# Layer normalisation of the expert and scan inputs moved from VectorE to GpSimd

## Chip, core and metric

The kernel runs on one core of a Trainium2 chip. The metric is device time in microseconds (us) for one launch. The time shown before the change is the median of three runs. Engines are called by their names: TensorE (PE, with its weight loads as PEld), VectorE (DVE), ScalarE (ACT), GpSimd (POOL) and SyncE (SP).

## Reference

The input X has the shape (8, 512, 128). Four residual blocks follow each other, each on the layer-normalised rows of x:

```
x = x + attention(layernorm(x))      # 8 batches of 512 rows, softmax, times a decay matrix
x = x + experts(layernorm(x))
x = x + scan(layernorm(x))
x = x + experts(layernorm(x))        # same weights as the second

layernorm(x) = (x - mean(x)) / sqrt(var(x) + 1e-5)          # over the 128 columns
experts(x): gates = top-8 of softmax(x @ router_w + router_b) over 64 experts, renormalised
            sum over 64 experts of gate * (silu(x @ w1[e] + b1[e]) @ w2[e] + b2[e])
            plus 2 shared experts without gates
scan(x):    u_t = B_w x_t + B_b;  state_t = tanh(state_{t-1} * exp(A) + u_t), 512 steps
            y = C_w state + C_b + D_w x + D_b
```

The arithmetic is float32. Where float32 products go through TensorE's faster form, an operand is split into a high part and a low part (the rest), and the products of the parts are added.

## The kernel before

`res` holds x in SBUF. Its rows are cut into eight chunks of 512 rows: a chunk c is one row tile of 128 positions for four batches, so every chunk has 128 partitions and 4 blocks of 128 columns. A *job* is one pass of the experts over one chunk. There are 16 jobs: one for each chunk and each of the two expert blocks. `JOBS` puts them in order: the first seven chunks of the first expert block, then second-block and first-block jobs in turn. A job has 20 *slots*, one for each group of 128 hidden units (4 shared, 16 routed). The whole program is one list of slots; every engine goes through it in the same order, and in each slot it does what is due for it there.

In a slot, TensorE makes the first product of hidden group j (three matmuls, L899 to L901) into one of three PSUM banks, and the second product of the group four slots earlier (L874, L875 and L880 for the ten split groups, L883 for the others). ScalarE applies silu (L566) and makes the high part hid_hi (L575). VectorE multiplies by the gates (L699), one slot behind silu. The low part hid_lo is made by GpSimd for seven groups of a job (L503) and by VectorE for three (L707).

Between these, tables of due slots place the other work. `PREPARE` (relative to the start of a job) places the preparation of its input and its gates: statistics and their aggregation on VectorE (L614, L620, L623), the power -1/2 that gives 1/sqrt(var + eps), called rstd, on GpSimd (L449), the normalisation of the four blocks into `xn` on VectorE in two pairs (L628, `apply0` and `apply2`), the transposes of `xn` by TensorE (L804), the copy and split of the result, the router's logits, and the routing instructions of VectorE (L745 to L782). `SCAN_IN` (relative to the end of a first-block job) places the same for the input of the scan, eight times, into `xns`: statistics at 8, aggregation at 9, the two pairs of the normalisation at 10 and 11, the transposes at 12, and the projection at 14.

The recurrence has 512 steps for each batch group; a step is one instruction of VectorE (u, L719) and a tanh of ScalarE (st, L579) of two columns. `steps_at` puts 8 steps in 3 slots, between the other instructions of those two engines. It runs from about 233 to 617 us.

Attention comes first (to about 135 us). Its own normalisation is on ScalarE. Two of the experts' inputs are prepared while it still runs.

`ln_step` and `rstd_ready` are semaphores: VectorE adds one to `ln_step` after the statistics, the aggregation, the addition of eps and the last normalisation, so four for each use; TensorE's transposes wait for all four. Each engine handles its instructions in program order, so an instruction that waits holds up all behind it on that engine.

Of the kernel before, what the change touches and what calls it, by code (L numbers as in the profile page):

```python
# [8 lines left out]
ALU = mybir.AluOpType  # L9
# [66 lines left out]
def job(half, c):  # L76
    return JOBS.index((half, c))
# [6 lines left out]
def end(half, c):  # L84
    return begin(half, c) + NH
# [16 lines left out]
def steps_at(s):  # L102
# [8 lines left out]


PREPARE = {
    "stats": -21, "aggregate": -20, "apply0": -18, "apply2": -17, "transpose": -14, "high": -12,
    "logits": -12, "low": -11, "maxima": -11, "replace": -10, "below_max": -10, "tanh": -9,
    "reciprocal": -8, "choose": -7, "scale": -5, "gateT": -3, "gate_parts": 3,
}
FINISH = {"evacuate": 5, "transpose": 7, "add": 7}
SCAN_IN = {"stats": 8, "aggregate": 9, "apply0": 10, "apply2": 11, "transpose": 12, "bu": 14}
SCAN_OUT = {"direct": 0, "product": 1, "add": 2}  # L120


def slot(task, what, c):
    if task in ("prepare1", "prepare2"):
        return begin(int(task[-1]) - 1, c) + PREPARE[what]
    if task in ("finish1", "finish2"):
        return end(int(task[-1]) - 1, c) + FINISH[what]
    if task == "scan_in":
        return end(0, c) + SCAN_IN[what]
    if task == "attend":  # L130
        return ATTEND_FIRST + ATTEND_SLOTS * c + ATTEND[what]
    return scan_out_slot(c) + SCAN_OUT[what]
# [44 lines left out]
def fills(bank, task, what, c):  # L177

    return FILLS[bank].index((slot(task, what, c), SIDE[bank].index((task, what)), c))
# [11 lines left out]
def program(nc, X, Wqk, Wv, ropes, Dtab, ident, W1, W2, B1, B2, SB2, RW, RB, Acol, BwT, Bb, Ck, CD, DwT,  # L191
            gates, out):
    ctx = ExitStack()
    with ctx:
        def sb(name, shape, dt=F32, within=ctx):
            return within.enter_context(nc.sbuf_tensor(name, shape, dt))

        def sem(name):
            return ctx.enter_context(nc.semaphore(name))
# [3 lines left out]
        hid_ps, y_ps, bu = ps[0:3], ps[3:5], ps[7]  # L203
# [29 lines left out]
        stats = [sb(f"stats{i}", [P, 4, 6]) for i in range(3)]  # L233
        mv = [sb(f"mv{i}", [P, 4, 2]) for i in range(3)]
        veps = [sb(f"veps{i}", [P, 4]) for i in range(3)]
        rstd = [sb(f"rstd{i}", [P, 4]) for i in range(3)]
        xn = sb("xn", [P, 4, D])
        xT = sb("xT", [P, 512])
        xns = sb("xns", [P, 4, D])
# [57 lines left out]
        ln_step = [sem("ln_step"), sem("scan_ln_step"), sem("attn_ln_step")]  # L297
        rstd_ready = [sem("rstd_ready"), sem("scan_rstd_ready"), sem("attn_rstd_ready")]
# [43 lines left out]
        def weight_group(g):  # L342
            return bass.ds(g * (NH * P // SPLITS), NH * P // SPLITS)
# [6 lines left out]
        def block_of(c):  # L350
            return res[:, c // 2, c % 2 * G:(c % 2 + 1) * G]
# [15 lines left out]
        def due(s, task, what):  # L367
            return [c for c in range(NC) if slot(task, what, c) == s]
# [71 lines left out]
        @block.gpsimd  # L440
        def _(pool):
            nc.gpsimd.memset(mhalf[:], -0.5)
            nc.gpsimd.memset(ones[:], 1.0)
            nc.gpsimd.memset(cd[:], 0.0)
            nc.gpsimd.memset(st[:, TI - 1, :, P - 1], 0.0).then_inc(consts_ready, 1)

            def inv_std(n, i=0):
                pool.wait_ge(ln_step[i], 4 * n + 3)
                nc.gpsimd.tensor_tensor(rstd[i][:], veps[i][:], mhalf[:], ALU.pow).then_inc(rstd_ready[i], 1)  # L449

            def rotated(b, i):
                dst = (qT, kT)[i]
                if b > 0:
                    pool.wait_ge(filled[1], fills(1, "attend", "score3", b - 1) + 1)
                for bank, what in ((4, "qk"[i]), (5, "qk"[i] + "_swapped")):
                    pool.wait_ge(emptied[bank], fills(bank, "attend", what, b) + 1)
                nc.gpsimd.tensor_tensor(dst[:], rot[:, 2 * i], rot[:, 2 * i + 1], ALU.add).then_inc(qk_ready, 1)

            pool.wait_ge(consts_ready, 1)

            def attend(s):
                for i in range(2):
                    for b in due(s, "attend", ("add_q", "add_k")[i]):
                        rotated(b, i)
                for b in due(s, "attend", "aggregate"):
                    inv_std(b, 2)
                for b in due(s, "attend", "split_low"):
                    if 1 <= b <= SPLITS:
                        group = weight_group(b - 1)
                        pool.wait_ge(split_hi, b)  # L470
                        nc.gpsimd.tensor_tensor(w1l[:, group], w1[:, group], w1h[:, group].bitcast(F32), ALU.subtract)
                        nc.gpsimd.tensor_tensor(w2l[:, group], w2[:, group], w2h[:, group].bitcast(F32),
                                                ALU.subtract).then_inc(split_lo, 1)

            def stages(s):
                attend(s)
                for i, task in enumerate(("prepare1", "prepare2")):
                    for c in due(s, task, "aggregate"):
                        inv_std(job(i, c))
                    for c in due(s, task, "high"):  # L480
                        q = job(i, c)
                        if q >= 2:
                            pool.wait_ge(hid_done, (q - 1) * NH)
                        pool.wait_ge(emptied[S0], fills(S0, task, "transpose", c) + 1)
                        nc.gpsimd.tensor_scalar(xh[q % 2][:], xT[:], 1.0, 0.0, ALU.mult, ALU.add).then_inc(xh_ready, 1)
                    for c in due(s, task, "gate_parts"):
                        q = job(i, c)
                        if q > 0:
                            pool.wait_ge(used, (q - 1) * NH + B2_AT + 1)
                        pool.wait_ge(gates_twice[q % 2], 16 * (q // 2 + 1))  # L490
                        nc.gpsimd.tensor_scalar(gate_hi[:], gateT[q % 2][:], 1.0, 0.0, ALU.mult, ALU.add).then_inc(gate_parts, 1)
                        pool.wait_ge(gate_parts, 2 * q + 1)
                        nc.gpsimd.tensor_tensor(gate_lo[:], gateT[q % 2][0:NE], gate_hi[0:NE].bitcast(F32),
                                                ALU.subtract).then_inc(gate_parts, 1)
                for c in due(s, "scan_in", "aggregate"):
                    inv_std(c, 1)

            def low_part(s):
                for q, j in behind(s, HI_LAG):
                    if j in LO_POOL:  # L500
                        n = q * NH + j
                        pool.wait_ge(hi_ready, nth(SPLIT, q, j))
                        nc.gpsimd.tensor_tensor(hid_lo[:, n % NPB], hid[:, n % NSB], hid_hi[:, n % NPB].bitcast(F32),  # L503
                                                ALU.subtract).then_inc(lo_pool, 1)

            slots(None, None, low_part, stages)
# [103 lines left out]
        @block.vector  # L610
        def _(dve):
            def ln_stats(n, x, i=0):
                for k in range(4):
                    last = nc.vector.bn_stats(stats[i][:, k], x[:, k])  # L614
                last.then_inc(ln_step[i], 1)

            def ln_aggregate(n, i=0):
# [3 lines left out]
                last.then_inc(ln_step[i], 1)  # L621
                dve.wait_ge(ln_step[i], 4 * n + 2)
                nc.vector.tensor_scalar(veps[i][:], mv[i][:, :, 1], EPS, None, ALU.add).then_inc(ln_step[i], 1)  # L623

            def ln_apply(n, x, y, blocks, i=0):
                dve.wait_ge(rstd_ready[i], n + 1)
                for k in blocks:
                    last = nc.vector.tensor_scalar(y[:, k], x[:, k], mv[i][:, k, 0:1], rstd[i][:, k:k + 1],  # L628
                                                   ALU.subtract, ALU.mult)
                if 3 in blocks:  # L630
                    last.then_inc(ln_step[i], 1)

            def attend(s):
                for i in range(TI):
# [89 lines left out]
            def stages(s):  # L724
# [5 lines left out]
                for i, task in enumerate(("prepare1", "prepare2")):  # L730
# [5 lines left out]
                        ln_stats(job(i, c), block_of(c))  # L736
                    for c in due(s, task, "aggregate"):
                        ln_aggregate(job(i, c))
                    for k in (0, 2):
                        for c in due(s, task, f"apply{k}"):  # L740
                            ln_apply(job(i, c), block_of(c), xn, (k, k + 1))
                    for c in due(s, task, "low"):
                        q = job(i, c)
                        dve.wait_ge(xh_ready, q + 1)
# [1 line left out]
                    for c in due(s, task, "maxima"):  # L746
# [6 lines left out]
                        for k in range(G):  # L753
                            last = nc.vector.max(top[:, k], lg[:, 0, k])
                        last.then_inc(route_step, 1)
                    for c in due(s, task, "replace"):
                        dve.wait_ge(route_step, job(i, c) * ROUTE + 1)
                        for k in range(G):
                            last = nc.vector.match_replace(lg[:, 1, k], top[:, k], lg[:, 0, k], LOWEST)
# [28 lines left out]
                    ln_stats(c, block_of(c), 1)  # L788
                for c in due(s, "scan_in", "aggregate"):
                    ln_aggregate(c, 1)  # L790
                for k in (0, 2):
                    for c in due(s, "scan_in", f"apply{k}"):
                        ln_apply(c, block_of(c), xns, (k, k + 1), 1)
                for c in due(s, "scan_in", "bu"):
                    dve.wait_ge(filled[S1], fills(S1, "scan_in", "bu", c) + 1)
                    nc.vector.tensor_scalar(bu_of(c), ps[S1][:, 0:P], bb[:], None, ALU.add).then_inc(emptied[S1], 1)
# [219 lines left out]
```

## Time and profile before

| | us |
|---|---|
| median of 3 runs | 750.05 (748.96 to 751.45) |
| profiled execution, its own time | 749.8 |
| its span, first to last instruction | 748.0 |
| TensorE busy | 688.4 |
| VectorE busy | 556.8 |
| ScalarE busy | 449.5 |
| GpSimd busy | 252.9 |

The span is what the trace covers; the execution's own time has 1.8 us more around it. Busy times are sums over the span. Matmuls are pipelined and their ends are modelled, so a busy TensorE is not one at its peak. Durations on GpSimd are rough. The mean granted clock of TensorE over the span is 0.991 of full speed.

### The profile page before, as it was taken

To read this page: it belongs to the slowest core of one execution; us is meant where nothing else is said; L and a number is where in the kernel's file an instruction comes from. 1 tells how busy PE (TensorE), PEld (TensorE's weight loads), DVE (VectorE), ACT (ScalarE), POOL (GpSimd) and SP (SyncE) were. 2 spreads that over 40 slices of the span, in tenths; PEclk is the share of its full clock that TensorE was granted. 3 is DMA by queue.
4 is the path that set the end of the run, shared out by engine and by line. 5 is a ranking of instruction groups with operands and counts; after the bars stand their busy time and mean duration, and the time that the engine had idled before them with its cause. 6 is when DMAs were issued, how large, how long until landed. Compare 5 with 4: busy or idle time off the path is not lost.

```text
span 748.0 us, 10293 instructions
## 1 busy us (share of the span) xinstructions
PE 688.4 (92%) x2952; PEld 461.4 (62%) x2952; DVE 556.8 (74%) x1731; ACT 449.5 (60%) x1193; POOL 252.9 (34%) x226
## 2 busy tenths in 40 slices
PE   2899998899999989899889899998989999999997
PEld 1566765667676656566556566565755557767674
DVE  2788887576878787879787877878787877676642
ACT  2354442456566667575767657666757674656563
POOL 1343521234352423233423333242323333334332
PEclk9999999899999999999999999999999999999999
DMA  9200000558291908182553729090927474558390
GB/s 317 64 1 1 1 1 2 128 112 187 60 216 37 219 4 198 40 178 62 125 115 91 149 57 197 15 225 6 205 46 163 91 152 102 129 125 191 86 226 18
DMA packets 50401, 81.18 MB, mean 109 GB/s; under 512 B 6053, under 2 KB 14761, under 8 KB 49961
## 3 DMA queue, kind: packets, MB, share of 16 engines
q1 hardware_dynamic: 50056, 79.02, 47.4%
q10 hardware_dynamic: 288, 1.51, 0.5%
q8 instruction: 23, 0.38, 0.2%
q14 instruction: 34, 0.27, 0.1%
HBM read 76.31 MB, written 4.19 MB: 108 GB/s over the span
## 4 chain that ended last, share of the span: by engine, by line
PE 49%; DVE 24%; ACT 15%; issue 7%; DMA 2%; POOL 1%; POOLq 0%; SPq 0%; DVEq 0%; ACTq 0%
PE bank L883 9%; DVE u L719 6%; ACT st L579 5%; ACT bank L566 5%; PE bank L899 5%; PE bank L804 5%; PE bank L900 5%; PE bank L901 5%; DVE hid L699 4%; PE bank L829 4%; PE bank L820 3%; PE bank L853 3%; DVE hid_lo L707 3%; PE bank L880 3%; PE bank L874 2%
## 5 line engine op out<-in xcount | busy, mean ns | idle before, releaser
L503 POOL TENSOR_TENSOR hid_lo<-hid,hid_hi 128x512 fp32r<-128x512 f32 x112 | 145.0, 1295 | 375.7 <-ACT hid_hi L575 375.7
L566 ACT ACTIVATE bank<-bank,b 128x512 f32<-128x512 f32 x256 | 167.0, 652 | 71.4 <-PE bank L901 69.9
L699 DVE TENSOR_TENSOR hid<-bank,spread 128x512 f32<-128x512 f32 x256 | 174.9, 684 | 45.5 <-ACT bank L566 40.3
L899 PE MATMUL bank<-xh,w1l 128*128 128x512 f32 x320 | 178.9, 559 | 3.7 <-DVE hid L699 3.5
L579 ACT ACTIVATE st<-u 128x2 f32<-128x2 f32 x512 | 104.1, 203 | 116.9 <-DVE u L719 115.6
L883 PE MATMUL bank<-hid,w 128*128 128x512 f32 x320 | 164.6, 596 | 0.0
L719 DVE SCALAR_TENSOR_TENSOR u<-st,aexp,bank 128x2 f32<-128x2 f32 x512 | 107.4, 210 | 74.1 <-ACT st L579 73.6
L900 PE MATMUL bank<-xl,w1h 128*128 128x512 f32 x320 | 126.9, 397 | 0.0
L901 PE MATMUL bank<-xh,w1h 128*128 128x512 f32 x320 | 126.7, 396 | 0.0
L575 ACT CAST hid_hi<-hid 128x512 fp32r<-128x512 f32 x160 | 97.3, 608 | 1.3 <-DVE hid L699 1.3
L899 PEld LDWEIGHTS bank<-xh,w1l 128*128 128x128 f32 x320 | 61.0, 191 | 44.4 <-DVE hid L699 19.5
L880 PE MATMUL bank<-hid_lo,w2h 128*128 128x512 f32 x160 | 69.0, 431 | 18.7 <-DVE hid_lo L707 12.3
L900 PEld LDWEIGHTS bank<-xl,w1h 128*128 128x128 f32 x320 | 61.2, 191 | 29.7 <-issue 25.0
L901 PEld LDWEIGHTS bank<-xh,w1h 128*128 128x128 f32 x320 | 60.6, 189 | 14.1
L883 PEld LDWEIGHTS bank<-hid,w 128*128 128x128 f32 x320 | 60.5, 189 | 14.3 <-issue 0.5
L874 PE MATMUL bank<-hid_hi,w2l 128*128 128x512 f32 x160 | 65.1, 407 | 0.1
L875 PE MATMUL bank<-hid_hi,w2h 128*128 128x512 f32 x160 | 63.0, 394 | 0.0
L880 PEld LDWEIGHTS bank<-hid_lo,w2h 128*128 128x128 f32 x160 | 30.1, 188 | 45.4 <-DVE hid_lo L707 21.7
L566 ACT ACTIVATE hid<-bank,b 128x512 f32<-128x512 f32 x64 | 43.2, 679 | 11.5 <-PE bank L901 11.2
L449 POOL TENSOR_TENSOR rstd<-veps,mhalf 128x4 f32<-128x4 f32 x32 | 32.4, 1014 | 51.0 <-DVE veps L623 50.1
L707 DVE TENSOR_TENSOR hid_lo<-hid,hid_hi 128x512 fp32r<-128x512 f32 x48 | 42.4, 883 | 9.0 <-ACT hid_hi L575 9.0
L829 PEld LDWEIGHTS bank<-v,pd 128*128 128x128 f32 x256 | 33.9, 198 | 9.6 <-issue 9.6
(99 smaller groups left out, 881.3 us busy)
## 6 DMA issues: line engine op xcount, KB each, us to landing
spread<-gates SPq DMA_DIRECT2D x256, 256.0 KB, 9.0
w<-W SPq DMA_DIRECT2D x2, 1280.0 KB, 8.8
res<-X SPq DMA_DIRECT2D x8, 256.0 KB, 7.0
gates<-gateT SPq DMA_DIRECT2D x16, 128.0 KB, 2.2
gateT<-gates SPq DMA_DIRECT2D x16, 128.0 KB, 6.0
out<-res SPq DMA_DIRECT2D x8, 256.0 KB, 8.1
rope<-ropes ACTq DMA_DIRECT2D x1, 1024.0 KB, 5.6
dtab<-Dtab ACTq DMA_DIRECT2D x1, 448.0 KB, 6.5
```

Source lines behind the costliest of these rows:

```text
L503: nc.gpsimd.tensor_tensor(hid_lo[:, n % NPB], hid[:, n % NSB], hid_hi[:, n % NPB].bitcast(F32), ALU.subtract).then_inc(lo_pool, 1)
L566: nc.scalar.activation(act_out, hid_ps[n % NHP][:], ACT.Silu, bias=b1[:, j:j + 1]).then_inc(silu_ready, 1)
L575: nc.scalar.copy(hid_hi[:, n % NPB], hid[:, n % NSB]).then_inc(hi_ready, 1)
L579: nc.scalar.activation(st[:, c, :, t], u[:], ACT.Tanh).then_inc(st_ready, 1)
L699: nc.vector.tensor_tensor(hid[:, n % NSB], hid_ps[n % NHP][:], spread[:, r // GC % NGB, r % GC], ALU.mult).then_inc(gated_ready, 1)
L719: nc.vector.scalar_tensor_tensor(u[:], before, aexp[:], drive, ALU.mult, ALU.add).then_inc(u_ready, 1)
L874: nc.tensor.matmul(y[:], w2l[:, cols], high, start=(j == 0), stop=False)
L880: nc.tensor.matmul(y[:], w2h[:, cols], low, start=False, stop=(j == NH - 1)).then_inc(used, 1)
L883: nc.tensor.matmul(y[:], w2[:, cols], hid[:, n % NSB], start=False, stop=(j == NH - 1)).then_inc(used, 1)
L899: nc.tensor.matmul(first[:], w1l[:, cols], xh[q % 2][:], start=True, stop=False)
L900: nc.tensor.matmul(first[:], w1h[:, cols], xl[q % 2][:], start=False, stop=False)
L901: nc.tensor.matmul(first[:], w1h[:, cols], xh[q % 2][:], start=False, stop=True).then_inc(hid_done, 1)
```

## The change

VectorE no longer normalises `xn` and `xns`. GpSimd does it, four instructions right behind its power, in the slot of the aggregation. The entries `apply0` and `apply2` leave both tables; the other entries stay where they are. VectorE's statistics of these two kinds wait, from their second use on, until the normalisation before has added its one to `ln_step`. The attention's normalisation is not touched.

```diff
 PREPARE = {
-    "stats": -21, "aggregate": -20, "apply0": -18, "apply2": -17, "transpose": -14, "high": -12,
+    "stats": -21, "aggregate": -20, "transpose": -14, "high": -12,
...
-SCAN_IN = {"stats": 8, "aggregate": 9, "apply0": 10, "apply2": 11, "transpose": 12, "bu": 14}
+SCAN_IN = {"stats": 8, "aggregate": 9, "transpose": 12, "bu": 14}
...
         @block.gpsimd
+            def ln_apply(n, x, y, i=0):
+                for k in range(4):
+                    if k == 0:
+                        pool.wait_ge(rstd_ready[i], n + 1)
+                    last = nc.gpsimd.tensor_scalar(y[:, k], x[:, k], mv[i][:, k, 0:1], rstd[i][:, k:k + 1],
+                                                   ALU.subtract, ALU.mult)
+                last.then_inc(ln_step[i], 1)
...
                     for c in due(s, task, "aggregate"):
                         inv_std(job(i, c))
+                        ln_apply(job(i, c), block_of(c), xn)
...
                 for c in due(s, "scan_in", "aggregate"):
                     inv_std(c, 1)
+                    ln_apply(c, block_of(c), xns, 1)
...
         @block.vector
             def ln_stats(n, x, i=0):
+                if i < 2 and n > 0:
+                    dve.wait_ge(ln_step[i], 4 * n)
...
-            def ln_apply(n, x, y, blocks, i=0):
-                dve.wait_ge(rstd_ready[i], n + 1)
-                for k in blocks:
-                    last = nc.vector.tensor_scalar(y[:, k], x[:, k], mv[i][:, k, 0:1], rstd[i][:, k:k + 1],
-                                                   ALU.subtract, ALU.mult)
-                if 3 in blocks:
-                    last.then_inc(ln_step[i], 1)
...
-                    for k in (0, 2):
-                        for c in due(s, task, f"apply{k}"):
-                            ln_apply(job(i, c), block_of(c), xn, (k, k + 1))
...
-                for k in (0, 2):
-                    for c in due(s, "scan_in", f"apply{k}"):
-                        ln_apply(c, block_of(c), xns, (k, k + 1), 1)
```

## Rows read from the trace of the kernel before

**Rows 1.** The page's first part: busy us (share of the span) and instructions by engine.
```profile
PE 688.4 (92%) x2952; PEld 461.4 (62%) x2952; DVE 556.8 (74%) x1731; ACT 449.5 (60%) x1193; POOL 252.9 (34%) x226
```

**Rows 2.** Waits: who waited for whom, us in total, times, longest us.
```profile
DVE u L719 <- ACT st L579: 73.6, 221, 1.7
...
PE bank L804 <- DVE xns L628: 11.7, 8, 1.9
```

**Rows 3.** The chain that ended last, in order of time: start us, us, what.
```profile
190.85 0.60 DVE xns L628 x2
...
610.86 0.52 DVE xn L628 x2
```

**Rows 4.** Timeline of TensorE, transposes of xn of four jobs: start us, us.
```profile
252.36 0.60 PE L804 MATMUL bank<-idn,xn 128*128 128x128 f32 x4
...
293.02 0.60 PE L804 MATMUL bank<-idn,xn 128*128 128x128 f32 x4
...
653.41 0.60 PE L804 MATMUL bank<-idn,xn 128*128 128x128 f32 x4
...
685.85 0.60 PE L804 MATMUL bank<-idn,xn 128*128 128x128 f32 x4
```

**Rows 5.** Groups by line: count, busy us, mean ns, idle us before and its releasers.
```profile
L628 DVE TENSOR_SCALAR xn<-res,mv,rstd 128x128 f32<-128x128 f32 x64 | 20.1, 357 | 5.9 <-POOL rstd L449 5.9
...
L628 DVE TENSOR_SCALAR xns<-res,mv,rstd 128x128 f32<-128x128 f32 x32 | 9.5, 340 | 0.0
```

**Rows 6.** Timeline at the first and the last scan input, in brackets idle before.
```profile
189.19 1.01 POOL L449 TENSOR_TENSOR rstd<-veps,mhalf 128x4 f32<-128x4 f32 x1
...
192.62 0.66 PE L804 MATMUL bank<-idn,xns 128*128 128x128 f32 x4 [0.94 <-DVE xns L628]
...
505.34 1.02 POOL L449 TENSOR_TENSOR rstd<-veps,mhalf 128x4 f32<-128x4 f32 x1 [0.40 <-DVE veps L623]
...
507.27 0.60 DVE L628 TENSOR_SCALAR xns<-res,mv,rstd 128x128 f32<-128x128 f32 x2
...
507.78 0.21 DVE L719 SCALAR_TENSOR_TENSOR u<-st,aexp,bank 128x2 f32<-128x2 f32 x1
...
508.51 0.21 DVE L719 SCALAR_TENSOR_TENSOR u<-st,aexp,bank 128x2 f32<-128x2 f32 x1
...
508.99 0.22 DVE L719 SCALAR_TENSOR_TENSOR u<-st,aexp,bank 128x2 f32<-128x2 f32 x1 [0.27 <-ACT st L579]
...
509.12 0.60 DVE L628 TENSOR_SCALAR xns<-res,mv,rstd 128x128 f32<-128x128 f32 x2
...
509.63 0.21 DVE L719 SCALAR_TENSOR_TENSOR u<-st,aexp,bank 128x2 f32<-128x2 f32 x1
...
509.77 0.66 PE L804 MATMUL bank<-idn,xns 128*128 128x128 f32 x4 [1.91 <-DVE xns L628]
```

**Rows 7.** Groups by line on GpSimd, two of its small or one-input kinds.
```profile
L485 POOL TENSOR_SCALAR xh<-xT 128x512 fp32r<-128x512 f32 x16 | 10.0, 623 | 0.0
...
L442 POOL MEMSET mhalf<- 128x4 f32 x1 | 0.1, 102 | 0.3 <-POOLq L1008 0.3
```

**Rows 8.** Windows: us, busy us by engine, granted clock, DMA share, GB/s.
```profile
507.00:511.00 4.00, 2.09 (x11) 1.13 (x10) 3.45 (x14) 2.56 (x9) 0.00 (x0) 1.00 0.00 0
390.00:393.00 3.00, 3.00 (x7) 1.42 (x5) 2.97 (x6) 1.48 (x5) 1.27 (x1) 0.50 0.00 0
```

**Rows 9.** Timeline of GpSimd and VectorE, then L623 by source: ns min/median/max.
```profile
141.35 1.29 POOL L503 TENSOR_TENSOR hid_lo<-hid,hid_hi 128x512 fp32r<-128x512 f32 x1 [1.11 <-ACT hid_hi L575]
...
187.81 1.27 POOL L503 TENSOR_TENSOR hid_lo<-hid,hid_hi 128x512 fp32r<-128x512 f32 x1 [2.41 <-ACT hid_hi L575]
187.92 1.19 DVE L623 TENSOR_SCALAR veps<-mv 128x4 f32<-128x4 f32 x1
...
192.83 1.29 POOL L503 TENSOR_TENSOR hid_lo<-hid,hid_hi 128x512 fp32r<-128x512 f32 x1 [2.63 <-ACT hid_hi L575]
...
L623 DVE TENSOR_SCALAR veps<-mv x32: 169/170/1186, 9.2 to 677.0; 128x4 f32<-128x4 f32 x32
```

## The prediction

> **What bounds the kernel now.** I read the page's first part first: TensorE is busy for 688.4 of the 748.0 us span, VectorE 556.8, ScalarE 449.5, GpSimd 252.9 [rows 1]. The reader should see that TensorE is nearly full and GpSimd two thirds idle, and that VectorE, which the change relieves, is not the fullest engine. So the question is where VectorE's normalisation is waited for, and the table of waits answers it [rows 2]: TensorE stands still for 11.7 us in 8 waits for VectorE's xns, one for each of the 8 scan inputs, and never for xn. The same table shows VectorE's step u waiting 73.6 us for ScalarE's st: the recurrence goes back and forth between the two.
>
> The chain that ended last, in order of time, holds 32 pieces of VectorE's normalisation, of which the first and the last stand in [rows 3]: 16 of xns with 8.4 us and 16 of xn with 8.2, together 16.6 us. Around them the chain runs through VectorE and ScalarE and not through matmuls. The transposes of xn of successive jobs say the same [rows 4]: a job with the recurrence and a scan input lasts 40.7 us (252.36 to 293.02), one with neither 32.4 (653.41 to 685.85). What VectorE and ScalarE do beside the matmuls costs up to 8 us a job.
>
> **The change, part by part.** *Removed from VectorE:* 96 instructions with 20.1 and 9.5 us of busy time and 5.9 us of idle time ahead of them, 35.5 us of the engine [rows 5]. VectorE is not waited for everywhere, so only the following parts of it count.
>
> *The scan input, 8 times.* I took the last of the eight apart [rows 6]. The power ends at 505.34 + 1.02 = 506.36. VectorE finishes routing instructions, normalises two blocks at 507.27, does two or three steps and a gating, then normalises the other two at 509.12. TensorE's transposes start at 509.77 after standing still for 1.91 us, so TensorE was ready at 507.86, 1.50 us after the power. At the first (192.62, wait 0.94) the same subtraction gives 191.68 - 190.20 = 1.48. Seven of the eight leave 1.45 to 1.50 us; their waits are twice 0.95 and five times 1.91, and the eighth has the small rest of the 11.7.
>
> *Price of one normalisation on GpSimd.* No row shows GpSimd with operands that differ by partition. Its tensor_scalar over 512 columns takes 0.623 us and its memset of 4 columns 0.102 [rows 7]; the line through both rises by 1.03 ns a column and gives 0.23 us for 128. Below stands a quarter of 0.623, 0.16. Above stands the power, 1.02 us on only 4 columns [rows 6], the only small instruction of GpSimd that reads tensors. I take 0.30: near the line, since the instruction is the same, and a little above, since two columns of operands must be fetched as well. Four take 1.20 us, with 0.05 for the semaphore 1.25, less than the 1.50 that TensorE leaves. The wait is gone up to 0.36 us each, and it is as long as now (at the 1.91 us sites) only at (1.50 + 1.91 - 0.05) / 4 = 0.84.
>
> *What that is worth.* At the first two scan inputs (190 and 225 us), where no recurrence runs yet, I take TensorE's wait, 2 x 0.95 = 1.9 us. At the other six the upper bound is the wait, 9.8 us together. The lower bound is the chain. The first pair delays the next step u by its full 0.5 us (507.78 instead of 507.3, while ScalarE is idle). Steps with nothing between follow each other in 0.48 us (508.51 to 508.99), across the second pair in 0.64 (508.99 to 509.63), since most of the pair lies in the shadow of ScalarE's tanh: 0.17 [rows 6]. That is 0.7 us, against up to 1.9 of wait. TensorE would run ahead and then meet VectorE's late gating. I take 1.0 at each, 6.0 us in all, nearer to the chain, because VectorE is busy for 3.45 of the 4.00 us there [rows 8].
>
> *The experts' input.* TensorE never waits for xn [rows 2]. Ten of the sixteen fall in the recurrence and nine have pieces in the chain. There each of two pairs stretches a step as the second pair of [rows 6] does, by 0.17: 9 x 0.35 = 3.2 us, at most the chain's 8.2, at least nothing. In the attention stage, at the first experts' job and in the last two jobs other engines' work covers it; without that cover it would be 4 x 0.34 us each.
>
> *The clock.* A wait of 1.91 us like that of [rows 6] stands ahead of the stretch of 390 to 393 us, where the granted clock is 0.50, the lower level of 1.2 GHz; behind the wait at 509.77 it stays 1.00 [rows 8]. Two of the eight waits are followed by such a fall of some 3.4 us. While VectorE sets the pace, slow matmuls cost little; I take 0 and keep half of the two stretches, 3.4 us, as a bound.
>
> *Added on GpSimd.* 96 x 0.30 = 29 us, on an engine idle for 495. The next hid_lo in its order, on which a product of TensorE waits, comes behind each burst. Between the power and that instruction GpSimd is idle for 1.11 us at 141.35, where the chain hangs on a DMA and nothing is lost; otherwise for 2.63 us at the two tightest places (192.83 is one) [rows 9] and for 3.4 or more elsewhere. 1.25 fits, and it stops fitting at 0.64 each. Its copy xh and its gate parts come three slots later or more. DMA queues are not passed: GpSimd issues none.
>
> *Contention.* From 187.81 GpSimd subtracts for 1.27 us; VectorE's veps, issued at 187.92, takes 1.19 us and ends with it [rows 9], where its median is 170 ns. (The Trainium skill, "SBUF — State Buffer", section "Who interferes with whom", has a rule for it: VectorE's two-port forms and those with two SBUF inputs exclude GpSimd for whole instructions, and whoever issues first wins. The row agrees.) In a burst behind the scan input's power, of that kind is only the instruction at L763 with two inputs in SBUF. It may wait for one normalisation of 0.3 us, and a normalisation for its 0.4: with half of that hidden I lose 1.0 us over the six. At most each of the 16 bursts inside the recurrence holds VectorE's chain up by half its length, 9.6 us.
>
> *The new wait* at the head of the statistics looks at a normalisation about 20 slots old: 0.
>
> **Sum.** 1.9 + 6.0 + 3.2 - 1.0 = 10.1 us off the profiled execution's 749.8: 739.7. The median of the three runs is 750.05, 0.25 above; I predict 740.
>
> **Rivals.** (1) *GpSimd is slow with such operands*, and the result is slower. At the power's 1.0 us each a burst is 4.1 us, so TensorE waits 4.1 - 1.5 = 2.6 at seven scan inputs, 18.2 instead of 11.4, 6.8 more; hid_lo starts 0.6 to 1.5 us late behind most of the 24 bursts, of which a third may reach TensorE, 5 more; 3.2 come back: 758.6. It decides from 0.84 each. For it speaks the power, against it the 0.62 of the same instruction on four times the columns. (2) *TensorE's waits only move.* VectorE and ScalarE set the pace, TensorE soon waits for gating instead, and the steps next to xn wait for ScalarE's casts anyway: 0.7 x 8 less the 1.0 of contention, 745.4. For it speak the chain and the length of the jobs. (3) *The chain gives back all*, 16.6, and the clock 3.4: 730. For it speaks that 11.7 us are real standing still, against it the floor of 0.48 us a step. (4) *The shared access counts.* As a mechanism of this kernel: 16 bursts in the recurrence, each holding VectorE's chain for half of 1.2 us, take back 9.6 of the 11.1 us gained: 748.5. (That is what the rule of the Trainium skill named above would do at its worst.) Against it: few instructions that mind lie in those stretches.
>
> **Chances.** Forecast (736 to 743) 0.45, rival 1 0.10, rival 2 0.20, rival 3 0.15, rival 4 0.10. The range leaves out most of rival 1 and the end of rival 3: 731 to 751. About 2.2 us, 0.3%, is what a measurement of this kernel can tell from no change. Faster by more: the forecast, rival 3 and most of rival 2, 0.78; within it: rival 4 and some of rival 2, 0.11; slower: rival 1 and a little of 4, 0.11.
>
> **What would show it.** Right: tensor_scalar of 128 columns on GpSimd at 0.25 to 0.36 us, little or no wait of the transposes of xns, steps 0.48 apart where a pair stood, VectorE near 527 us busy, no longer waits of TensorE for GpSimd's hid_lo. Wrong: normalisations of 0.6 us and more, a wait of TensorE for GpSimd's xns, L763 or other instructions of VectorE stretched inside the bursts, or the 11.7 us found again as waits for the gating.

## The result, and the profile after

The changed kernel takes 742.92 us (median of 4 runs, 740.37 to 744.38) against 750.59 for the kernel before in the same measurement: a ratio of 0.9897, 95% interval 0.9863 to 0.993, 7.7 us less. The forecast was 740 us, in a range of 731 to 751. The profiled execution of the changed kernel is its fastest, 740.37 us; its span is 738.6, 9.4 less than before.

The page's first part, busy us by engine, answers [rows 1]:

```profile
PE 681.5 (92%) x2952; PEld 457.8 (62%) x2952; DVE 530.6 (72%) x1635; ACT 448.3 (61%) x1193; POOL 332.9 (45%) x322
```

VectorE lost 26.2 us, near the forecast's 527. GpSimd gained 80 instead of 29. The groups by line say why, and answer [rows 5]:

```profile
L455 POOL TENSOR_SCALAR xn<-res,mv,rstd 128x128 f32<-128x128 f32 x64 | 53.2, 845 | 1.7
...
L455 POOL TENSOR_SCALAR xns<-res,mv,rstd 128x128 f32<-128x128 f32 x32 | 25.1, 799 | 0.9
```

One normalisation of xns costs 0.80 us on GpSimd, not 0.30. A burst of four (the four normalisations of one input, one behind the other) is then 3.2 us, and the table of waits, to hold against [rows 2], shows TensorE waiting for xns a little longer than before, only for another engine:

```profile
DVE u L723 <- ACT st L589: 82.0, 245, 1.8
...
PE bank L802 <- POOL xns L455: 12.8, 7, 1.9
...
PE bank L878 <- POOL hid_lo L513: 9.0, 19, 2.6
```

The last scan input in the timeline (start us, us, in brackets idle before) answers [rows 6]:

```profile
497.47 1.04 POOL L449 TENSOR_TENSOR rstd<-veps,mhalf 128x4 f32<-128x4 f32 x1 [0.40 <-DVE veps L635]
...
498.62 3.15 POOL L455 TENSOR_SCALAR xns<-res,mv,rstd 128x128 f32<-128x128 f32 x4
...
501.82 0.66 PE L802 MATMUL bank<-idn,xns 128*128 128x128 f32 x4 [1.82 <-POOL xns L455]
...
502.75 1.75 DVE L769 RECIPROCAL den<-den 128x256 f32<-128x256 f32 x1
```

TensorE's wait there is 1.82 instead of 1.91 us. What has moved is VectorE. The same stretch at the third scan input, from VectorE's subtraction of the maximum (L763 before, L764 after) to the reciprocal, first before and then after:

```profile
263.45 0.43 DVE L763 TENSOR_TENSOR lg<-lg,top 128x256 f32<-128x256 f32 x1
...
268.00 1.75 DVE L768 RECIPROCAL den<-den 128x256 f32<-128x256 f32 x1
```

```profile
261.56 0.43 DVE L764 TENSOR_TENSOR lg<-lg,top 128x256 f32<-128x256 f32 x1
...
265.26 1.75 DVE L769 RECIPROCAL den<-den 128x256 f32<-128x256 f32 x1
```

4.55 us have become 3.70, 0.85 less, with TensorE still waiting 1.81 us in between. This is the largest of the six scan inputs in the recurrence: the same section is shorter by 0.85, 0.51, 0.51, 0.67, 0.51 and 0.66 us there, 3.7 us in all.

The first row of the waits has grown. VectorE's step u waits for ScalarE's st 82.0 us instead of 73.6, so part of what VectorE was relieved of is now standing still.

The reader should next ask in which stage the 9.4 us lie. The transposes of xn mark the jobs. With those near 117, 180, 251 and 610 us as marks (the first, third, fifth and fourteenth), the timelines of the two kernels and of seven of the experiments below give this table (us; the last column says when the granted clock fell to 0.5, for 3.4 us each time where nothing else is said, the end left out):

| kernel | 117 to 180 | 180 to 251 (two scan inputs, no recurrence before 233) | 251 to 610 (recurrence) | clock falls near |
|---|---|---|---|---|
| before | 64.5 | 71.5 | 363.1 | 131, 148, 267, 390 |
| changed | 61.3 | 71.8 | 355.2 | none |
| only xn on GpSimd | 62.2 | 70.4 | 361.1 | 385, 426 |
| only xns on GpSimd | 64.5 | 72.8 | 358.8 | 130, 147 |
| only xn, one block of four | 64.4 | 71.3 | 362.7 | 131, 148, 267, 308, 390, 510 |
| before, gate_lo yields | 61.4 | 70.4 | 360.2 | 385, 504 |
| changed, one block of four | 64.6 | 68.6 | 357.3 | 146 (6.8 us) |
| changed, transposes later | 61.9 | 68.7 | 357.3 | 385, 505 |
| before, transposes later | 64.5 | 71.0 | 367.2 | 130, 147, 393, 434 (6.8 us) |

The marks before are 116.45, 180.91, 252.36 and 615.42 us. Of the 9.4 us, 3.1 lie in the first stretch, 7.9 in the recurrence; 0.4 are given back between, and 1.2 by attention and the end.

The first stretch goes with the clock. The windows of 125 to 155 us (us, busy us by engine, granted clock, DMA share, GB/s), before and after:

```profile
125.00:155.00 30.00, 24.70 (x117) 19.22 (x116) 19.58 (x50) 13.98 (x26) 7.09 (x6) 0.89 0.56 120
```

```profile
125.00:155.00 30.00, 24.92 (x132) 18.45 (x131) 20.38 (x58) 15.22 (x28) 11.89 (x11) 1.00 0.58 125
```

TensorE issued 132 matmuls instead of 117 in 30 us. In the table, kernels with two falls there (or one of double length) need 64.4 to 64.6 us for this stretch, those with none 61.3 to 62.2, with and without the change's parts. The five traces that are not in the table fit in between and above: 62.9 to 63.2 us in the four with one fall, 65.4 in the one with two.

In the recurrence a fall can cost as much or nothing, by its place. The job from about 415 to 457 us lasts 41.9 to 43.0 us in the eleven traces without a fall in it, 44.5 and 44.3 in the two with one (only xn on GpSimd is one of them), and 46.7 with the 6.8 us of the last row of the table. The job from 252 to 293 us lasts 40.7 us in the kernel before with a fall in it, and 40.8 without in the kernel before with later transposes.

### The profile page after: what moved, and what is told of

Read it like the earlier page. It is cut to its first block, busy times and chain, and to the rows that moved or that the text cites. A ratio compares the mean times of both kernels' runs of the same rounds, so it can differ in the third digit from the quotient of the medians.

```text
span 738.6 us, 10315 instructions
## 1 busy us (share of the span) xinstructions
PE 681.5 (92%) x2952; PEld 457.8 (62%) x2952; DVE 530.6 (72%) x1635; ACT 448.3 (61%) x1193; POOL 332.9 (45%) x322
## 4 chain that ended last, share of the span: by engine, by line
PE 51%; DVE 17%; ACT 17%; issue 7%; POOL 4%; DMA 3%; SPq 0%; POOLq 0%; DVEq 0%; ACTq 0%
PE bank L881 9%; ACT st L589 5%; PE bank L897 5%; PE bank L802 5%; PE bank L898 5%; PE bank L899 5%; ACT bank L576 5%; DVE u L723 4%; PE bank L827 4%; PE bank L818 3%; PE bank L851 3%; ACT hid_hi L585 3%; PE bank L878 3%; DVE hid L703 3%; POOL xns L455 3%
## 5 line engine op out<-in xcount | busy, mean ns | idle before, releaser
L455 POOL TENSOR_SCALAR xn<-res,mv,rstd 128x128 f32<-128x128 f32 x64 | 53.2, 845 | 1.7
```

The lines of the kernel that those rows point to most:

```text
L455: last = nc.gpsimd.tensor_scalar(y[:, k], x[:, k], mv[i][:, k, 0:1], rstd[i][:, k:k + 1], ALU.subtract, ALU.mult)
```

## Experiments

**The two halves of the change.** Each was run alone. The edits are shown against the changed kernel. The experts' half keeps VectorE's pairs for xns:

```diff
-SCAN_IN = {"stats": 8, "aggregate": 9, "transpose": 12, "bu": 14}
+SCAN_IN = {"stats": 8, "aggregate": 9, "apply0": 10, "apply2": 11, "transpose": 12, "bu": 14}
...
                 for c in due(s, "scan_in", "aggregate"):
                     inv_std(c, 1)
-                    ln_apply(c, block_of(c), xns, 1)
...
```

> Only the experts' input (xn) is normalised on GpSimd; the scan input (xns) stays on VectorE in its two pairs. Theory A (VectorE's relief pays, in the recurrence, for both inputs alike; TensorE's wait for xns has only changed its owner): over half of the change's gain is kept, a ratio to the kernel before near 0.993, TensorE's wait for xns near 11.7 us again. Theory B (the gain is the clock's: the kernel before has four stretches of 3.4 us at the lower clock, the changed one none before its end): the ratio follows the number of such stretches in this kernel's trace, 0.990 with none, 1.000 with four. Theory C (the relief at the scan input is all of it): a ratio of 1.000.

745.01 us against 750.67: ratio 0.9927 (0.9902 to 0.9951), with 11.4 us of TensorE waiting for xns.

The scan's half is the same edit on the other table:

```diff
-    "stats": -21, "aggregate": -20, "transpose": -14, "high": -12,
+    "stats": -21, "aggregate": -20, "apply0": -18, "apply2": -17, "transpose": -14, "high": -12,
...
                         inv_std(job(i, c))
-                        ln_apply(job(i, c), block_of(c), xn)
...
```

> Only the scan input (xns) is normalised on GpSimd; the experts' input stays on VectorE. Theory A: a ratio near 0.996 to 0.997, TensorE's wait for xns near 12.8 us as in the changed kernel. Theory B: by the number of stretches at the lower clock, 0.990 with none. Theory C: the whole gain, 0.990.

747.37 us: ratio 0.9951 (0.9932 to 0.9969), TensorE's wait for xns 12.6 us. The halves are 5.5 and 3.7 us, together 9.2 against 7.7 for the whole, whose interval times 750.6 reaches from 5.3 to 10.3: they add up within what is measured. Theory C falls. Theory B can't be decided by one trace of each: each half has two falls instead of four, so by the scale of theory B both should be at 0.995. The scan's half is there, the experts' half is below it. The mean granted clock of every single run helps. Runs of the changed kernel have 0.993 to 0.999 (median 0.996), the medians of the kernel before in three measurements are 0.989, 0.990 and 0.992. Over the 51 runs of the kernel before in them, 0.001 of clock goes with about 0.3 us of time. By that the clock is an estimated 1 to 2 us of the 7.7. And at a like clock a difference stays: at 0.993 the changed kernel took 744.4 us (one run), the kernel before 749.0 to 752.6 (twelve runs). So theory B falls as the only cause.

The first two scan inputs of the scan's half lost instead of gaining (72.8 against 71.5 us), as GpSimd's burst is waited for 1.8 us where VectorE was for 0.94. But the experts' half is larger than the 3.2 us that its step was given, though TensorE never waited for xn; that had to be explained.

**A shorter burst.** Three of four blocks are left out and hold a constant from the start:

```diff
...
-                for k in range(4):
-                    if k == 0:
-                        pool.wait_ge(rstd_ready[i], n + 1)
-                    last = nc.gpsimd.tensor_scalar(y[:, k], x[:, k], mv[i][:, k, 0:1], rstd[i][:, k:k + 1],
-                                                   ALU.subtract, ALU.mult)
-                last.then_inc(ln_step[i], 1)
+                pool.wait_ge(rstd_ready[i], n + 1)
+                nc.gpsimd.tensor_scalar(y[:, 3], x[:, 3], mv[i][:, 3, 0:1], rstd[i][:, 3:4],
+                                        ALU.subtract, ALU.mult).then_inc(ln_step[i], 1)
```

> The changed kernel with one block of four normalised in each burst; the three others are left out and hold a constant from the start, so a burst takes 0.8 us instead of 3.2. All other instructions are as in the changed kernel. If the length of the burst is what TensorE waits for, its 12.8 us of waiting for xns go to zero, and, by the full wait, the ratio to the kernel before falls from 0.990 to 0.973. If VectorE and ScalarE set the pace and the wait only moves, the wait goes to zero but the ratio stays at 0.985 to 0.990.

741.35 us: ratio 0.9875 (0.9853 to 0.9897). TensorE's wait for xns is gone from the matmuls, and the whole gives no more than the changed kernel within the intervals. In its timeline TensorE transposes without a wait, and VectorE reaches the reciprocal at the same moment as with the long burst:

```profile
261.52 0.42 DVE L763 TENSOR_TENSOR lg<-lg,top 128x256 f32<-128x256 f32 x1
...
262.30 0.60 PE L801 MATMUL bank<-idn,xns 128*128 128x128 f32 x4
...
265.23 1.75 DVE L768 RECIPROCAL den<-den 128x256 f32<-128x256 f32 x1
```

3.71 us again, against 3.70 with TensorE waiting. So in the recurrence VectorE and ScalarE set the pace, and TensorE's 1.8 us at a scan input are slack that it spends there or later. The total alone would not show this, since two opposite things are in it: ahead of the recurrence the short burst gains 3.2 us (68.6 against 71.8), and in the four jobs of the race described below VectorE loses about 1.0 us that it does not lose in the changed kernel.

**The transposes one slot later**, in the changed kernel and in the kernel before:

```diff
-SCAN_IN = {"stats": 8, "aggregate": 9, "transpose": 12, "bu": 14}
+SCAN_IN = {"stats": 8, "aggregate": 9, "transpose": 13, "bu": 14}
```

> The changed kernel with the scan input's transposes due at slot 13 instead of 12, nothing else. TensorE then has about 2 us more before it needs xns and should not wait for it, with all of the computation in place. By the full wait the ratio to the kernel before is 0.973, by the pace of VectorE and ScalarE 0.985 to 0.990. If the copy and the projection behind the transposes become late in their turn, a wait of TensorE at the projection or of VectorE at bu appears and the ratio is 0.990 or above.

738.87 us: ratio 0.9841 (0.9819 to 0.9863). The matmuls' wait for xns is gone; 7.2 us of waiting for ScalarE's copy of the transposes have appeared instead, as the expectation's last case had it, yet without its ratio. By the table the gain over the changed kernel is made ahead of the recurrence (68.7 against 71.8 us), where TensorE's wait is a loss; inside it there is none (357.3 against 355.2, with two falls of the clock that the changed kernel has not).

> The kernel before, with the scan input's transposes due at slot 13 instead of 12; nothing else. If the wait of TensorE for xns is a loss of its own, this gives as much as it gave the changed kernel, 0.994, and the wait goes from 11.7 us to about zero. If VectorE and ScalarE set the pace in the recurrence and only the two scan inputs ahead of it are TensorE's, 2 x 0.95 us, the ratio is 0.997 or above.

751.51 us against 751.19: ratio 1.0014 (0.9997 to 1.0031). So the 11.7 us of waiting for xns in [rows 2] were worth nothing by themselves, by the interval 0.2 us at most. Even ahead of the recurrence only 0.5 of the 1.9 us came back in its trace (71.0 against 71.5). Its long recurrence of 367.2 us is the clock's: the job with the 6.8 us at the lower clock alone is 4.1 us longer, and the median of its twelve runs shows none of it.

**Who loses the shared access.** In four jobs GpSimd's gate_lo and VectorE's hid_lo of group 2 are issued within about 0.1 us of each other. Before, and then in the changed kernel:

```profile
250.14 1.28 POOL L493 TENSOR_TENSOR gate_lo<-gateT,gate_hi 64x512 fp32r<-64x512 f32 x1
250.24 1.73 DVE L707 TENSOR_TENSOR hid_lo<-hid,hid_hi 128x512 fp32r<-128x512 f32 x1
...
252.02 0.50 PE L880 MATMUL bank<-hid_lo,w2h 128*128 128x512 f32 x1 [0.85 <-DVE hid_lo L707]
```

```profile
244.01 3.58 POOL L455 TENSOR_SCALAR xn<-res,mv,rstd 128x128 f32<-128x128 f32 x4
...
249.40 0.68 DVE L711 TENSOR_TENSOR hid_lo<-hid,hid_hi 128x512 fp32r<-128x512 f32 x1
249.52 1.71 POOL L502 TENSOR_TENSOR gate_lo<-gateT,gate_hi 64x512 fp32r<-64x512 f32 x1
```

Whoever comes second takes 1.7 us. The burst of xn ends at 247.59, so late that GpSimd's own hid_lo and its gate parts behind it slip, and GpSimd comes second. The same holds near 370, 490 and 610 us, in the three kernels that have the full burst of xn on GpSimd (changed, experts' half, transposes later). In the kernel before, in the scan's half, in the changed kernel with one block of four and in the kernel before with later transposes VectorE comes second in all four.

What the race costs can be read from the two of these jobs that have no scan input in them, from about 458 to 496 and from 577 to 615 us. In all twelve traces with the gate parts in slot 3, they last 37.9 to 38.4 us where VectorE comes second and 36.9 to 37.3 where GpSimd comes second or waits: about 1.0 us each time. To test it, the experts' half got the short burst:

> As the kernel with only the experts' input on GpSimd, but the burst normalises one block of four; the other three are left out and hold a constant. VectorE is relieved exactly as there, only GpSimd's burst is 0.8 us instead of 3.2. Theory A (the relief of VectorE pays): the same gain or more, a ratio to the kernel before of 0.993 or below. Theory D (the long burst pays, because it puts GpSimd's gate parts about 0.1 us behind VectorE's hid_lo instead of ahead of it, in four jobs near 250, 370, 490 and 610 us, so that GpSimd and not VectorE is held up for 1 us): the ratio returns to 0.998 to 1.000, and hid_lo on VectorE takes 1.7 us in those four jobs again.

749.91 us against 751.19: ratio 0.9978 (0.9967 to 0.9989), clear of the 0.9902 to 0.9951 with the long burst. VectorE is relieved alike, so the relief for xn is worth about 1.6 us, and the rest, 3.9 us, hangs on the *length* of GpSimd's burst. By the table (64.4 against 62.2, then 71.3 against 70.4 and 362.7 against 361.1) 2.2 us lie in the first stretch, where the clock falls with the short burst and not with the long one, and 2.5 behind it, where the races are. In the medians the clock is less: 0.989 with the short burst and 0.9915 with the long one, an estimated 0.8 us by the slope above. Near 250, 370 and 610 us VectorE's hid_lo takes 1.7 us again:

```profile
250.24 1.28 POOL L500 TENSOR_TENSOR gate_lo<-gateT,gate_hi 64x512 fp32r<-64x512 f32 x1
250.35 1.72 DVE L716 TENSOR_TENSOR hid_lo<-hid,hid_hi 128x512 fp32r<-128x512 f32 x1
```

Near 490 us it does not: there the two are issued at 493.88 and 493.87, VectorE's takes 0.68 us and GpSimd's 1.84. That job lasts 36.9 us, and the one of 577 to 615 us, where VectorE is second, 37.9. So one race had gone here too, and the relief for xn by itself may be less than 1.6 us.

Next, the kernel before with the gate parts moved out of the way:

```diff
-    "reciprocal": -8, "choose": -7, "scale": -5, "gateT": -3, "gate_parts": 3,
+    "reciprocal": -8, "choose": -7, "scale": -5, "gateT": -3, "gate_parts": 7,
```

> The kernel before, with GpSimd's gate parts due at slot 7 of the job instead of 3, where VectorE has no subtraction of two SBUF tensors; nothing else. Theory D: the stretched hid_lo on VectorE (17 of 48 over 0.8 us, 9 us in sum) disappear, and the ratio is 0.992 or below without any normalisation moved. Theory A: the stretches disappear but the ratio stays at 0.997 to 1.000, since the relief is what counts. If the gates come late for the product of slot 14, a wait of TensorE for gate_lo shows and the ratio is above 1.

751.4 us: ratio 1.0003 (0.9987 to 1.0018). No hid_lo of VectorE is stretched, and still nothing is won: the miss of theory D. The table of waits shows a wait that the kernel before has not:

```profile
DVE xl L745 <- POOL xh L485: 14.4, 15, 2.2
```

In slot 7 GpSimd's gate parts stand ahead of its copy xh for the next job, and VectorE's xl stands still for it, 15 times. In the job of 577 to 615 us this is 1.04 us, as much as the race gives, and the job lasts 38.1 us against 38.0. The shift took one wait of VectorE away and put another in its place. The same shift on top of the later transposes was as bad, with 14.6 us of this wait:

> The changed kernel with both shifts: the scan input's transposes at slot 13 and the gate parts at slot 7. Theory D: 0.984 was measured with the first shift alone; the second takes away the 8 us of stretches that are left on VectorE (15 over 0.8 us), of which perhaps half are waited for, so 0.979. Theory A: no further gain, 0.984.

743.28 us: ratio 0.9889 (0.9868 to 0.991), against 0.9841 without the shift.

A test that leaves everything in its slot is to let GpSimd yield, in every job:

```diff
                         pool.wait_ge(gate_parts, 2 * q + 1)
+                        pool.wait_ge(lo_dve, nth(LO_DVE, q, 2))
                         nc.gpsimd.tensor_tensor(gate_lo[:], gateT[q % 2][0:NE], gate_hi[0:NE].bitcast(F32),
```

> The kernel before, but GpSimd waits before gate_lo until VectorE has done its hid_lo of group 2 of the same job, so that in the four jobs near 250, 370, 490 and 610 us GpSimd yields and not VectorE; nothing else. Theory D (who loses that race is worth about 1.0 us each time): the 1.7 us hid_lo on VectorE disappear there and the time falls by 4 to 6 us, a ratio of 0.992 to 0.995. Theory A: a ratio of 1.000, because only the relief of VectorE pays.

746.56 us against 750.61: ratio 0.9944 (0.9924 to 0.9965), which is 4.2 us, without any normalisation moved. The place near 250 us:

```profile
247.84 0.69 DVE L708 TENSOR_TENSOR hid_lo<-hid,hid_hi 128x512 fp32r<-128x512 f32 x1
...
248.68 1.29 POOL L494 TENSOR_TENSOR gate_lo<-gateT,gate_hi 64x512 fp32r<-64x512 f32 x1 [1.03 <-DVE hid_lo L708]
```

In its trace the four jobs with the race are shorter by 1.0 to 1.1 us each, 4.1 us together. The trace also has no early falls of the clock (61.4 against 64.5 us in the first stretch), but its median shows nothing of the clock: the mean granted clock of its runs is 0.990 in the median, and 0.992 for the kernel before in the same measurement.

> The changed kernel with the scan input's transposes at slot 13 and the same yielding of gate_lo. In the changed kernel four of the races are already VectorE's; four or five others near 290, 327, 406, 449 and 566 us are not (hid_lo of 1.3 to 1.6 us). If those are waited for too, 0.980 against 0.984 with the shift alone; if not, 0.984.

738.29 us: ratio 0.9836 (0.9814 to 0.9858), the fastest version, but not told apart from 0.9841 without the yield. The races that were left in the changed kernel are worth little.

**The price of the operands.** First the same four instructions with other operands, immediate numbers for xn and one column for xns:

```diff
...
-                    last = nc.gpsimd.tensor_scalar(y[:, k], x[:, k], mv[i][:, k, 0:1], rstd[i][:, k:k + 1],
-                                                   ALU.subtract, ALU.mult)
+                    if i == 0:
+                        last = nc.gpsimd.tensor_scalar(y[:, k], x[:, k], 1.0, 0.0, ALU.mult, ALU.add)
+                    else:
+                        last = nc.gpsimd.tensor_scalar(y[:, k], x[:, k], rstd[i][:, k:k + 1], 0.0, ALU.mult, ALU.add)
```

> The changed kernel with the operands of the burst replaced: for the experts' input two immediate numbers (multiply by 1, add 0), for the scan input one column of operands and one immediate number. The normalisation is thereby left out or halved. If operands that differ by partition are what makes an instruction 0.80 us, the first kind takes 0.2 to 0.3 us and the second 0.5 to 0.6. If the price is that of any instruction of 128 columns, both take 0.8.

Groups by line on GpSimd:

```profile
L455 POOL TENSOR_SCALAR xn<-res 128x128 f32<-128x128 f32 x64 | 17.9, 308 | 1.4
L457 POOL TENSOR_SCALAR xns<-res,rstd 128x128 f32<-128x128 f32 x32 | 12.8, 418 | 0.8
```

0.31 us with immediate numbers, 0.42 with one column, 0.80 with two. Its single time was 741.57 us. Then the burst as two instructions over all four blocks, with the statistics broadcast along the columns:

```diff
...
+                nc.gpsimd.tensor_tensor(y[:], x, mv[i][:, :, 0:1].broadcast_to([P, 4, D]), ALU.subtract).then_inc(half_ready[i], 1)
+                pool.wait_ge(half_ready[i], n + 1)
+                nc.gpsimd.tensor_tensor(y[:], y[:], rstd[i][:].rearrange("p (k o) -> p k o", o=1).broadcast_to([P, 4, D]),
+                                        ALU.mult).then_inc(ln_step[i], 1)
```

> The changed kernel with each burst written as two tensor_tensor instructions of 512 columns, the statistics broadcast along the columns (subtract the mean, multiply by rstd), 1.27 us each as GpSimd's other subtractions. The burst is then 2.6 us instead of 3.2, TensorE waits 0.6 us less at each scan input, 7 to 8 us in all instead of 12.8. By the full wait the ratio to the kernel before is 0.984, if VectorE and ScalarE set the pace 0.989 to 0.990.

```profile
L454 POOL TENSOR_TENSOR xn<-res,mv 128x512 f32<-128x512 f32 x16 | 17.1, 1072 | 1.3
L456 POOL TENSOR_TENSOR xn<-xn,rstd 128x512 f32<-128x512 f32 x16 | 16.7, 1042 | 1.3
```

The burst is 2.2 us, TensorE waits 6.2 instead of 12.8, and the time is the changed kernel's: 742.95 us, ratio 0.9901 (0.9885 to 0.9918). This equality says nothing on the wait by itself, as three things are in it. TensorE's shorter wait gains 1.0 us ahead of the recurrence (70.8 against 71.8). VectorE comes second in the four races again (hid_lo of 1.7 us). And VectorE's subtraction at L764 takes 0.83 us instead of 0.42 or 0.43 at three of the scan inputs in the recurrence, so that the section to the reciprocal is 4.1 instead of 3.7 us there.

## Why the prediction was right, and which steps failed

The time lies within the range and 2.9 us from the forecast, the direction is right, and of 10.1 us expected 7.7 came. Not every step held, and the nearness is in part luck. The terms that the sum had would have brought some 4.5 us: 1.4 lost ahead of the recurrence, 4.3 gained in it by the scan's input, about 1.6 by the experts'. The other 3 us came from the race for the shared access and from the clock, for which the sum had nothing.

*The price of a normalisation failed.* I drew a line through a memset and a one-input instruction and added a little, 0.30. The line itself was not far off (0.23 against 0.31 for immediates); what was mis-sized is the fetching of two columns of operands, 0.5 us and not 0.07. The upper bound, the power's 1.0, held. So did the formula: at 0.84 each the wait should be as long as the 1.91 us before, and at 0.80 it is 1.81 to 1.88.

*Scan inputs ahead of the recurrence, 1.9 us, failed.* The wait grew from 0.94 to 1.88 at each. The scan's half lost 1.4 us in that stretch, so the step is wrong in sign and by 3.3 us. The wrong price broke it, since TensorE's wait counts here: without it (transposes later) the changed kernel gains 3.1 of the 3.7 us. In the kernel before, though, the same removal gave only 0.5 of the 1.9, so the full wait was too much to take even with the right price.

*Scan inputs in the recurrence, 1.0 each, were over-sized and held for a reason half right.* The six sections are 3.7 us shorter together, 0.6 each, and the whole recurrence of the scan's half is 4.3 us shorter, against 6.0 forecast. The floor that I took from the chain, 0.7, was the mechanism; the part above it for TensorE's wait was not, as the short burst and the later transposes show.

*The experts' input, 3.2 us, was mis-sized and its cause was another.* The relief is about 1.6 us or less (experts' half with the short burst, where one race had gone as well). (The rows give 0.16 a pair and not 0.17, which would make the step 2.9; nothing hangs on that.) The rest of the half's 5.5 came with the length of GpSimd's burst, most of it through the race of gate_lo and hid_lo, which I had not seen: near 250, 370, 490 and 610 us VectorE no longer loses 1.0 us. A part is the clock's early stretch, 2.2 us in the profiles and less in the medians. That the race alone has a price is shown on the kernel before, where GpSimd's yielding gave 4.2 us. I had the stretched instruction before me, 187.92 in [rows 9], and asked only what the new burst would hold up, not what it would push back.

*Contention, 1.0 lost, was over-sized.* Of the six scan inputs in the recurrence, L764 keeps its 0.42 to 0.43 us at three (261.56 is one) and takes 0.58 at the other three, 0.45 us in all. VectorE's hid_lo at 246.23 keeps 0.68 inside the burst of 244.01 to 247.59, which is itself 3.58 instead of 3.14 long: there GpSimd was held up and not VectorE. (The rule of the Trainium skill, "SBUF — State Buffer", section "Who interferes with whom", agrees with the 1.7 us of whoever is second in the race. What rival 4 made of it at its worst, VectorE held for half of every burst, did not come.)

*The clock, taken as 0, failed.* I looked only behind the scan inputs. Two falls stand at 131 and 148 us, and runs without them are 2.2 to 3.1 us shorter there. The 3.1 us are a third of the profiled gain. Why the changed kernel has no fall stays open: kernels with and without the burst show both. In the median the clock is an estimated 1 to 2 of the 7.7 us, by the slope above; the profiled execution, with the highest clock of the four, was 2.6 us below the median.

*Added on GpSimd:* TensorE's wait for its hid_lo went from 5.2 to 9.0 us; one of 2.6 us is at the first experts' job, where the chain hangs on a DMA. No loss was found in the jobs.

In the profiled span the stretches give attention +1.0, first stretch -3.1, second +0.4, recurrence -7.9 and end +0.2, which is -9.4. The second is what the halves show there, +1.4 for the scan's and -1.0 for the experts'. In the recurrence the scan's half shows 4.3 and three races at about 1.0 make 3.0; the 0.6 left over is a remainder and no measurement of the relief for xn.

Of the rivals, the first (slow operands) had its price half come true without its time, because it decides from 0.84. The second (waits only move) is what happens to TensorE in the recurrence; its time, 745.4, left out the race and the clock.

## What to carry to other kernels

A wait of the fullest engine is only worth what it paces: take it away with a shorter or left-out instruction before paying for it. When an engine is given more work, ask which of its later instructions slip and against whom they then run; here the slip of one instruction by a few tenths of a microsecond was worth more than the relief for xn that the change was for, and one wait, added to the kernel before, gave 4.2 us. To move the later instruction to another slot gave nothing, since it then stood in front of something else. Price an instruction by a row with the same kind of operands, since columns of operands can cost more than the data.

## What was not expected of the hardware

GpSimd's tensor_scalar over 128 columns took 0.31 us with two immediate numbers, 0.42 with one column of operands and 0.80 with two. Two tensor_tensor instructions over 512 columns with broadcast statistics took 1.07 and 1.04 us, less than the 1.27 of its subtractions of two full tensors (whose output, fp32r, is another) and less together than four tensor_scalar of 128. When two subtractions with both inputs in SBUF were issued 0.1 us apart on VectorE and GpSimd, the second took 1.7 to 1.8 us, on either engine, where they take 0.69 and 1.28 alone.
